# A GNN and attention kernel on one core: the first transfers and the order of the first units rearranged on all engines

## The chip, the core and the metric

The kernel runs on one core of one Trainium2 chip. The metric is the device time in microseconds of one execution. "The time" of a kernel is the median over several executions; details of where time goes come from one further execution that the hardware profiler recorded.

## What is computed

There are 16 graphs of 512 nodes with 128 features, each with a 0/1 adjacency matrix. Three layers of a gated graph network (a matrix product with the layer's weight, a sum over neighbours, a GRU cell), a layer norm, then a graph attention layer and another layer norm. Cut to what matters:

```python
A = (adj != 0).astype(x.dtype); h = x
for i in range(3):
    m = einsum('bnd,de->bne', h, weight[i])
    aggr = einsum('bst,bsd->btd', A, m)
    h = gru_cell(aggr, h, w_ih, w_hh, b_ih, b_hh)   # r, z: sigmoid; n = tanh(i_n + r*h_n)
x = layernorm(x + h)
g = x @ W; s1 = g @ a1; s2 = g @ a2
e = leaky_relu(s1[:, :, None] + s2[:, None, :], 0.2)
att = softmax(where(adj > 0, e, -9e15), axis=1)
out = layernorm(x + elu(einsum('bij,bjo->bio', att, g)))
```

## The kernel before, in words

The state of a graph is kept transposed, 128 features by 512 nodes, in `hT`. Each fp32 operand is split in a high part (rounded on ScalarE) and a low part (the difference, made by VectorE or GpSimd), and a product is made of three matmuls (`split_product`, L502). The layer weight is folded into the GRU's input weight once at the start: `fold_weights(k)` (L516) makes `w_ih` times weight k on TensorE, `fold_high` and `fold_low` split it into `wc_hi` and `wc_lo`.

A unit is a pair (graph g, layer k). Its work: `aggregate(g, k)` sums the neighbours' states with 8 matmuls into the bank `p_agg` (graph 0, layer 0 does it in four slices, `aggregate_first(s)`, one for each quarter of the adjacency as it is loaded); `agg_part` on ScalarE and then on VectorE splits the result; `hidden_r`, `hidden_n`, `hidden_z` are three matmuls each from the state, `message_r`, `message_n`, `message_z` three each from the aggregate; `gate_r`, `gate_z`, `gate_n`, `gate_hn` on ScalarE are the tanh and scaling; `make_t1`, `make_t2`, `make_d`, `make_e`, `make_h` on VectorE make the new state; `high_h` (ScalarE) and `low_h` (GpSimd) split it; `turn_h` transposes it into the one bank `p_nat`, and `high_nat`, `low_nat` split that for the next layer's aggregate. `make_edge(g)` on VectorE turns the loaded integers into the 0/1 matrix. After layer 2 `turn_h3` and `add_x` give the input of the first layer norm; `products`, `sum_dots`, `scale_dots`, `spread_s1` give s1 and s2; `leaky`, `mask_tile`, `exp_tile` the softmax; `attend` and `times_w` the attention product and its weight; `elu_min`, `elu_exponent`, `make_elu`, `add_elu` the elu; `node_stats`, `moments`, `root` and `normalize` both layer norms.

Nothing schedules at run time. Each engine has one written list of calls (`@block.sync`, `.gpsimd`, `.tensor`, `.scalar`, `.vector`), and semaphores between them. The list of the first units is written out; then a loop over t from 4 to 13 runs units (t-1, 1), (t, 0), (t-1, 2) and attention of graph t-3; then the last units are written out again. `UNITS` and `PLACE` give the order in which units finish, which the semaphore counts are built on. SP starts all transfers of x, xT, adjacency and results in its own list, ScalarE (ACT) those of the weights: first `w_hh` (192 KB), then the three layer weights and `w_ih` in one piece (384 KB), the bias columns (4 KB), and the attention weight in two layouts (128 KB).

`adj_in` is one buffer: the load of the next adjacency waits until the edge matrix has been made. `x_nat` is one buffer too: the load of x of the next graph waits for `low_x`. TensorE starts with 12 matmuls on the identity (`spin`, L510), whose results nobody reads.

Of the kernel before, what the change touches and what calls it, by code (L numbers as in the profile page):

```python
# [6 lines left out]
def gnn_gat_kernel(nc, x, x_T, adj, adj_T, weights, cols_in, out):  # L7
# [4 lines left out]
    B, P, NT, D = x.shape  # L12
# [12 lines left out]
    UNITS += [(t - k, k) for t in range(3, B - 1) for k in (2, 1, 0)]  # L25
    UNITS += [(B - 3, 2), (B - 1, 0), (B - 2, 1), (B - 1, 1), (B - 2, 2), (B - 1, 2)]
# [10 lines left out]
    with ctx:  # L37
# [102 lines left out]
        w_in = sem("w_in")  # L140
        gw_in = sem("gw_in")
# [99 lines left out]
        def _(sp):  # L241
# [101 lines left out]
        def _(pool):  # L343
# [9 lines left out]
            def root(b, which):  # L353
# [77 lines left out]
            low_h(0, 0)  # L431
            low_h(1, 0)
            low_x(2)
            low_h(0, 1)
            low_xT(2)
            low_h(1, 1)
            products(0)
            root(0, 0)
            low_xT(3)
            low_h(2, 0)  # L440
            low_x(3)
# [4 lines left out]
            root(1, 0)  # L446
            add_elu(0)
# [3 lines left out]
            for t in range(4, 13):  # L451
                b = t - LAG
                low_xT(t + 1)
                root(b - 1, 1)
                low_h(t - 1, 1)
                products(b + 1)
                root(b + 1, 0)
                add_elu(b)
# [4 lines left out]
            root(9, 1)  # L463
            low_h(12, 1)
            products(11)
            root(11, 0)
            add_elu(10)
# [3 lines left out]
            root(10, 1)  # L471
            low_xT(15)
            divide_x1(11)
            low_x(15)
            root(12, 0)
            products(12)
# [3 lines left out]
            root(13, 0)  # L480
            products(13)
# [3 lines left out]
            root(11, 1)  # L485
            add_elu(12)
            divide_x1(13)
            products(14)
            root(14, 0)
            root(15, 0)  # L490
            add_elu(13)
            divide_x1(14)
            root(12, 1)
            root(13, 1)
            add_elu(14)
            root(14, 1)
            root_half(0)
# [3 lines left out]
        def _(pe):  # L501
# [13 lines left out]
            def fold_weights(k):  # L515
                if k == 0:  # L516
                    pe.wait_ge(w_in, 16)
# [166 lines left out]
            spin(p_z, 12)  # L684
            fold_weights(0)
            fold_weights(1)
            aggregate_first(0)
            fold_weights(2)
            aggregate_first(1)
            aggregate_first(2)  # L690
            aggregate_first(3)
            hidden_r(0, 0)
            hidden_n(0, 0)
            message_r(0, 0)
            message_n(0, 0)
            hidden_z(0, 0)
            hidden_n(1, 0)
            message_z(0, 0)
            hidden_r(1, 0)
            aggregate(1, 0)  # L700
            hidden_z(1, 0)
            turn_h(0, 0)
            fold_a()
            message_r(1, 0)
            message_z(1, 0)
            message_n(1, 0)
# [3 lines left out]
            hidden_n(0, 1)  # L710
            turn_h(1, 0)
            message_r(0, 1)
            message_z(0, 1)
            message_n(0, 1)
            aggregate(1, 1)
            hidden_r(1, 1)
            hidden_n(1, 1)
            hidden_z(1, 1)
            message_r(1, 1)
            turn_h(0, 1)  # L720
            message_n(1, 1)
            message_z(1, 1)
            aggregate(0, 2)
            hidden_n(0, 2)
            hidden_r(0, 2)
            hidden_z(0, 2)
            message_r(0, 2)
            message_z(0, 2)
            message_n(0, 2)
            aggregate(2, 0)  # L730
            hidden_r(2, 0)
            hidden_n(2, 0)
            turn_h(1, 1)
# [6 lines left out]
            hidden_r(1, 2)  # L740
            hidden_n(1, 2)
            message_r(1, 2)
            hidden_z(1, 2)
            turn_h(2, 0)
# [1094 lines left out]
```

## Time and profile before

| | us |
|---|---|
| time, median of 3 executions (429.3 to 430.93) | 430.5 |
| the profiled execution's own time | 430.88 |
| its span, first to last instruction | 429.0 |
| TensorE (PE) busy | 407.5 (95%) |
| VectorE (DVE) busy | 383.0 (89%) |
| ScalarE (ACT) busy | 358.1 (83%) |
| GpSimd (POOL) busy | 224.8 (52%) |

The profile names a line (L556), an engine, an operation, and out<-in by the program's tile names without their buffer numbers. PEld is TensorE's weight load, which overlaps its matmuls. A busy time of matmuls is pipelined: each 128x512 matmul is shown with some 0.39 us and the next starts 0.23 us after it, so the distance of two starts tells the rate. An entry in brackets at the end of a row is the time the engine had been idle before, and who ended that.

### The profile page before, as it was taken

How to read it: one execution, taken by the hardware profiler on the slowest of the kernel's cores; microseconds unless marked ns; L12 is line 12 of the kernel's file. 1: busy time of each engine (PE TensorE's matmuls, PEld its weight loads, DVE VectorE, ACT ScalarE, POOL GpSimd, SP SyncE). 2: the span in 40 equal slices, each digit the busy share in tenths (PEclk: the TensorE clock that was granted, in tenths of full speed). 3: DMA queues.
4: the chain of work that ended last, by engine and by line, in shares of the span. 5: the costliest groups of instructions: out<-in, count | busy, mean ns of one | idle time of the engine just before them, and what ended most of it. 6: DMA issues, size and time to landing. Idle time of an engine off the chain costs nothing.

```text
span 429.0 us, 6720 instructions
## 1 busy us (share of the span) xinstructions
PE 407.5 (95%) x1846; PEld 309.7 (72%) x1846; DVE 383.0 (89%) x855; ACT 358.1 (83%) x711; POOL 224.8 (52%) x250
## 2 busy tenths in 40 slices
PE   7899999999999999999999999999999999899772
PEld 6577777777878687787878787787878777676642
DVE  1768999999999999999999999999999999989854
ACT  2566689798989898998989899998989759888885
POOL 1315164619284673919285573919375463644454
PEclk9999999999999999999999999999999999999988
DMA  7644213416061341516062341526062214020002
GB/s 253 224 179 163 109 50 128 191 50 247 24 241 54 136 160 37 235 49 247 24 229 66 126 165 40 237 49 246 26 216 104 98 24 150 3 97 4 22 1 98
DMA packets 15012, 51.49 MB, mean 120 GB/s; under 512 B 1792, under 2 KB 2304, under 8 KB 11008
## 3 DMA queue, kind: packets, MB, share of 16 engines
q1 hardware_dynamic: 14400, 50.34, 32.7%
q10 hardware_dynamic: 576, 0.73, 0.5%
q8 instruction: 16, 0.26, 0.2%
q14 instruction: 20, 0.16, 0.1%
HBM read 46.86 MB, written 4.19 MB: 119 GB/s over the span
## 4 chain that ended last, share of the span: by engine, by line
PE 84%; DVE 6%; ACT 3%; issue 3%; DMA 2%; POOL 1%; SPq 1%; DVEq 0%; POOLq 0%
PE p_agg L556 20%; PE p_gat L653 11%; PE p_r L503 5%; PE p_z L505 5%; PE p_z L503 5%; PE p_r L504 5%; PE p_r L505 5%; PE p_z L504 5%; PE p_nat L615 5%; PE p_gat L679 3%; PE p_in L503 2%; PE p_hn L503 2%; PE p_in L504 2%; PE p_in L505 2%; PE p_hn L505 2%
## 5 line engine op out<-in xcount | busy, mean ns | idle before, releaser
L556 PE MATMUL p_agg<-edge,nat_lo 128*128 128x512 f32 x188 | 75.6, 402 | 0.6 <-DVE edge L1340 0.5
L556 PE MATMUL p_agg<-edge,nat_hi 128*128 128x512 f32 x188 | 73.7, 392 | 0.0
L399 POOL TENSOR_TENSOR x_div<-x,inv_sum 128x512 f32<-128x512 f32 x15 | 15.6, 1043 | 108.0 <-DVE inv_sum L1440 107.9
L424 POOL TENSOR_TENSOR hT_lo<-hT,hT_hi 128x512 fp32r<-128x512 f32 x32 | 43.0, 1343 | 39.9 <-ACT hT_hi L947 39.9
L653 PE MATMUL p_gat<-prob,x_div 128*128 128x512 f32 x120 | 55.7, 608 | 1.8 <-POOL x_div L399 1.8
L1434 DVE CUSTOM_DVE_ANT_0 prob<-prob,off 128x512 f32<-128x512 f32 x64 | 52.6, 832 | 0.1
L986 ACT ACTIVATE prob<-prob,neg_max 128x512 f32<-128x512 f32 x64 | 46.1, 725 | 1.5 <-DVE neg_max L1434 1.5
L943 ACT ACTIVATE p_in<-p_in,cols 128x512 f32<-128x512 f32 x48 | 32.0, 666 | 13.7 <-DVE p_in L1358 13.5
L389 POOL TENSOR_TENSOR prod<-y,wa_mid 128x1024 f32<-128x1024 f32 x15 | 35.9, 2392 | 13.9 <-DVE y L1391 13.9
L556 PEld LDWEIGHTS p_agg<-edge,nat_lo 128*128 128x128 f32 x188 | 35.3, 188 | 9.3 <-issue 1.8
L653 PEld LDWEIGHTS p_gat<-prob,x_div 128*128 128x128 f32 x120 | 23.2, 194 | 26.0 <-issue 22.7
L1351 DVE SCALAR_TENSOR_TENSOR t<-p_r,hn 128x512 f32<-128x512 f32 x48 | 33.0, 688 | 9.0 <-ACT p_r L930 8.9
L556 PEld LDWEIGHTS p_agg<-edge,nat_hi 128*128 128x128 f32 x188 | 35.4, 188 | 7.7 <-issue 0.2
L930 ACT ACTIVATE p_r<-p_r,half_b 128x512 f32<-128x512 f32 x48 | 31.8, 662 | 9.6 <-PE p_r L505 9.5
L917 ACT ACTIVATE agg_hi<-p_agg 128x512 fp32r<-128x512 f32 x48 | 28.8, 600 | 13.2 <-PE p_agg L556 11.7
L980 ACT ACTIVATE prob<-p_gat,s 128x512 f32<-128x512 f32 x60 | 38.8, 684 | 0.0
L361 POOL TENSOR_TENSOR rstd<-var_eps,minus_half 128x4 f32<-128x4 f32 x31 | 37.9, 1223 | 0.0
L925 ACT ACTIVATE hn<-p_hn,half_b 128x512 f32<-128x512 f32 x48 | 33.1, 689 | 4.2 <-PE p_hn L505 3.8
L1345 DVE TENSOR_TENSOR agg_lo<-p_agg,agg_hi 128x512 fp32r<-128x512 f32 x48 | 33.0, 687 | 3.0 <-ACT agg_hi L917 3.0
L419 POOL TENSOR_TENSOR hT_lo<-hT,hT_hi 128x512 fp32r<-128x512 f32 x16 | 32.7, 2043 | 5.2 <-ACT hT_hi L908 5.2
L1358 DVE TENSOR_TENSOR p_in<-p_in,t 128x512 f32<-128x512 f32 x48 | 33.4, 695 | 1.5 <-DVE t L1351 0.4
L1365 DVE TENSOR_TENSOR p_in<-hT,p_in 128x512 f32<-128x512 f32 x48 | 32.9, 685 | 1.6 <-ACT p_in L943 1.5
(140 smaller groups left out, 1145.2 us busy)
## 6 DMA issues: line engine op xcount, KB each, us to landing
adjT_in<-in_adjT SPq DMA_DIRECT2D x16, 1024.0 KB, 5.5
adj_in<-in_adj SPq DMA_DIRECT2D x15, 1024.0 KB, 4.9
x_nat<-in_x SPq DMA_DIRECT2D x16, 256.0 KB, 2.6
hT<-in_xT SPq DMA_DIRECT2D x16, 256.0 KB, 2.6
x_res<-in_x SPq DMA_DIRECT2D x16, 256.0 KB, 5.1
out<-out_nat SPq DMA_DIRECT2D x15, 256.0 KB, 4.0
adj_in<-in_adj SPq DMA_DIRECT2D x4, 256.0 KB, 7.3
w_all<-in_weights ACTq DMA_DIRECT2D x1, 384.0 KB, 6.0
```

Of the source, the lines that this page charges most:

```text
L361: nc.gpsimd.tensor_tensor(g.rstd[:, which, :], g.var_eps[:, which, :], minus_half[:, :], ALU.pow)\
L389: nc.gpsimd.tensor_tensor(g.prod[:, :, :, :], g.y1[:, :, :].rearrange("p (o s) d -> p o s d", o=1).broadcast_to([P, 2, NT, D]), wa_mid[:, ...
L424: nc.gpsimd.tensor_tensor(hT_lo[g % RING][:, :], hT[g % RING][(k + 1) % 2][:, :], hT_hi[g % RING][:, :].bitcast(f32), ALU.subtract).then_i ...
L503: nc.tensor.matmul(dst, w_lo, r_hi, start=start, stop=False)
L504: nc.tensor.matmul(dst, w_hi, r_lo, start=False, stop=False)
L505: return nc.tensor.matmul(dst, w_hi, r_hi, start=False, stop=stop)
L556: last = nc.tensor.matmul(p_agg[:, :], part[g % RING][:, s * D:(s + 1) * D], edge[g % RING][:, s, :], start=(s == 0 and part is nat_lo), s ...
L653: last = nc.tensor.matmul(gat_bank(b)[:, :], g.x1_div[:, j, :], g.prob[:, j, :], start=(j == 0), stop=(j == NT - 1))
L980: nc.scalar.activation(g.prob[:, j, :], gat_bank(b)[:, :], ACT.Prelu, bias=g.s12[:, 1, j:j + 1], alpha=ALPHA)\
L986: nc.scalar.activation(g.prob[:, j, :], g.prob[:, j, :], ACT.Exp, bias=g.neg_max[:, j:j + 1], scale=-1.0, accum_out=g.col_sum[:, j:j + 1]) ...
L1358: nc.vector.tensor_tensor(n[:, :], n[:, :], t1[:, :], ALU.add).then_inc(t2_made, 1)
L1434: nc.vector.tensor_tensor_reduce(g.prob[:, j, :], g.prob[:, j, :], g.off[:, j, :], -1.0, 3e38, ALU.add, ALU.min, g.neg_max[:, j:j + 1]).th ...
```

## The change

On SP, xT of graph 0 is loaded third instead of fifth, ahead of the adjacency slices 1 to 3. On ACT, the 384 KB piece is divided: the first layer weight (64 KB) and `w_ih` (192 KB) stay at the start as two transfers; the second and third layer weight (128 KB, new semaphore `later_w_in`) and the attention weight go out in `load_later_weights`, which ACT calls after `high_xT(0)`. `fold_weights(1)` and `(2)` wait for `later_w_in`.

The lists of TensorE, ScalarE, VectorE and GpSimd are reordered from the start up to units (2, 1) and (3, 0); the loop and the last units keep their order. `root` is divided: the negated mean and the shift are in a new `shift`, called behind `root` (in one place, for graph 0, two calls later), so the order is variance, power, negated mean, shift. New waits are added on VectorE (`make_t1` on `t2_made`; `add_x`, `moments`, `make_off` for graphs from 2 on), and on ScalarE (`elu_min` from graph 2 on). The arithmetic is the same. The two lines that build `UNITS` give the same list.

```diff
             load_first_adj(0)
+            load_xT(0)
             load_first_adj(1)
             load_first_adj(2)
-            load_xT(0)
             load_first_adj(3)
...
             def fold_weights(k):
                 if k == 0:
-                    pe.wait_ge(w_in, 16)
+                    pe.wait_ge(w_in, 32)
+                else:
+                    pe.wait_ge(later_w_in, 16)
...
             act.dma_start(w_all[:, WHH:GWT], weights[:, WHH:GWT]).then_inc(whh_in, 16)
-            act.dma_start(w_all[:, W0:WHH], weights[:, W0:WHH]).then_inc(w_in, 16)
+            act.dma_start(w_all[:, W0:W0 + D], weights[:, W0:W0 + D]).then_inc(w_in, 16)
+            act.dma_start(w_all[:, WIH:WHH], weights[:, WIH:WHH]).then_inc(w_in, 16)
             act.dma_start(cols[:, :], cols_in).then_inc(cols_loaded, 16)
-            act.dma_start(w_all[:, GWT:GW + D], weights[:, GWT:GW + D]).then_inc(gw_in, 16)
+
+            def load_later_weights():
+                act.dma_start(w_all[:, W0 + D:WIH], weights[:, W0 + D:WIH]).then_inc(later_w_in, 16)
+                act.dma_start(w_all[:, GWT:GW + D], weights[:, GWT:GW + D]).then_inc(gw_in, 16)
...
                 pool.wait_ge(var_made[which], b + 1)
                 nc.gpsimd.tensor_tensor(g.var_eps[:, which, :], g.mv[:, which, :, 1], eps[:, :], ALU.add)\
                     .then_inc(eps_added[which], 1)
-                nc.gpsimd.tensor_tensor(g.minus_mean[:, which, :], g.mv[:, which, :, 0], minus_one[:, :], ALU.mult)\
-                    .then_inc(mean_negated[which], 1)
                 pool.wait_ge(eps_added[which], b + 1)
                 nc.gpsimd.tensor_tensor(g.rstd[:, which, :], g.var_eps[:, which, :], minus_half[:, :], ALU.pow)\
                     .then_inc(rstd_made[which], 1)
+
+            def shift(b, which):
+                g = attention(b)
+                nc.gpsimd.tensor_tensor(g.minus_mean[:, which, :], g.mv[:, which, :, 0], minus_one[:, :], ALU.mult)\
+                    .then_inc(mean_negated[which], 1)
                 pool.wait_ge(mean_negated[which], b + 1)
                 pool.wait_ge(rstd_made[which], b + 1)
...
             def elu_min(b):
                 act.wait_ge(gat_done, b + 1)
+                if b >= 2:
+                    act.wait_ge(y2_made, b - 1)
...
                 dve.wait_ge(r_tanh, PLACE[g, k] + 1)
+                if PLACE[g, k] >= 1:
+                    dve.wait_ge(t2_made, PLACE[g, k])
...
             def add_x(b):
                 dve.wait_ge(h3_turned, b + 1)
+                if b >= 2:
+                    dve.wait_ge(x1_made, b - 1)
...
                 dve.wait_ge(stats_made[which], b + 1)
+                if b >= 2:
+                    dve.wait_ge((x1_made, out_made)[which], b - 1)
...
                 dve.wait_ge(adjT_loaded, 16 * (b + 1))
+                if b >= 2:
+                    dve.wait_ge(masked, NT * (b - 1))
```

Of the new order, three places. First TensorE, from the warm-up to the gate products of unit (0, 0). `edge0`, `nat_lo0` and `nat_hi0` are the adjacency and x of graph 0, a pair of them one slice of the aggregate; `p_gat<-w_all` and `p_nat<-w_all` are folds; `hT_hi0` and `hT_lo0` are the parts of xT of graph 0. Before:

```order
L510 MATMUL p_z<-ident 128x128 x12
L520 MATMUL p_gat<-w_all 128x384
L520 MATMUL p_nat<-w_all 128x384
L538 MATMUL p_agg<-edge0,nat_lo0 128x512
L538 MATMUL p_agg<-edge0,nat_hi0 128x512
L520 MATMUL p_gat<-w_all 128x384
```

Then the other three slices, and the first gate product. Now:

```order
L529 MATMUL p_z<-ident 128x128 x12
L559 MATMUL p_agg<-edge0,nat_lo0 128x512
L559 MATMUL p_agg<-edge0,nat_hi0 128x512
L541 MATMUL p_gat<-w_all 128x384
L522 MATMUL p_r<-hT_hi0,whh_lo 128x512
L523 MATMUL p_r<-hT_lo0,whh_hi 128x512
L524 MATMUL p_r<-hT_hi0,whh_hi 128x512
L559 MATMUL p_agg<-edge0,nat_lo0 128x512
L559 MATMUL p_agg<-edge0,nat_hi0 128x512
```

The first slice comes before the first fold, and the gate products from xT stand between the slices; behind these rows come n, slice 2, fold 1, slice 3, z, fold 2 and the messages.

ScalarE from the start. `nat_hi0<-x_nat` is the high part of x, `hT_hi0<-hT00` that of xT, `whh_hi` that of `w_hh`, `wc_hi` those of the folds. Before:

```order
L890 DMA w_all<-in_weights 128x384
L891 DMA w_all<-in_weights 128x768
L892 DMA cols<-in_cols 128x8
L893 DMA w_all<-in_weights 128x256
L899 ACT_TABLE_LOAD
L899 ACTIVATE nat_hi0<-x_nat 128x512
L1038 ACTIVATE wc_hi<-p_gat 128x384
L908 ACTIVATE hT_hi0<-hT00 128x512
L1038 ACTIVATE wc_hi<-p_nat 128x384
L1033 ACTIVATE whh_hi<-w_all 128x384
```

Now:

```order
L911 DMA w_all<-in_weights 128x384
L912 DMA w_all<-in_weights 128x128
L913 DMA w_all<-in_weights 128x384
L914 DMA cols<-in_cols 128x8
L924 ACT_TABLE_LOAD
L924 ACTIVATE nat_hi0<-x_nat 128x512
L1060 ACTIVATE whh_hi<-w_all 128x384
L933 ACTIVATE hT_hi0<-hT00 128x512
L917 DMA w_all<-in_weights 128x256
L918 DMA w_all<-in_weights 128x256
L1065 ACTIVATE wc_hi<-p_gat 128x384
```

The copy of `w_hh` is now second, and two transfers are issued behind the copy of xT.

VectorE from the start; `edge0` rows are the slices of the first adjacency, `agg_lo` is the split of the first aggregate. Before:

```order
L1333 TENSOR_SCALAR edge0<-adj_in 128x512
L1506 TENSOR_TENSOR wc_lo<-p_gat,wc_hi 128x384
L1333 TENSOR_SCALAR edge0<-adj_in 128x512 x3
L1506 TENSOR_TENSOR wc_lo<-p_nat,wc_hi 128x384
L1511 TENSOR_TENSOR whh_lo<-w_all,whh_hi 128x384
L1345 TENSOR_TENSOR agg_lo<-p_agg,agg_hi 128x512
```

Now:

```order
L1547 TENSOR_TENSOR whh_lo<-w_all,whh_hi 128x384
L1361 TENSOR_SCALAR edge0<-adj_in 128x512 x3
L1542 TENSOR_TENSOR wc_lo<-p_gat,wc_hi 128x384
L1361 TENSOR_SCALAR edge0<-adj_in 128x512
L1552 TENSOR_TENSOR both_b<-cols 128x2
```

`whh_lo` is first instead of sixth, and the bias rows are made before the aggregate is split.

## Rows read from the trace of the kernel before

**Rows 1.** Steady window: length, busy of PE, PEld, DVE, ACT, POOL, clock, DMA share, GB/s.
```profile
144.60:168.80 24.20, 24.20 (x112) 18.57 (x111) 23.30 (x52) 22.10 (x45) 14.21 (x16) 1.00 0.37 131
```

**Rows 2.** The chain of waits that ended last, by engine.
```profile
PE 84%; DVE 6%; ACT 3%; issue 3%; DMA 2%; POOL 1%; SPq 1%; DVEq 0%; POOLq 0%
```

**Rows 3.** Timeline of the head, all engines: start us, us, engine, line.
```profile
1.65 4.85 PE L510 MATMUL p_z<-ident 128*128 128x128 f32 x24 [1.65 <-POOL eps L350]
...
6.87 0.43 DVE L1333 TENSOR_SCALAR edge<-adj_in 128x512 fp32r<-128x512 int32 x1 [6.87 <-DMA adj_in<-in_adj]
...
10.60 0.63 ACT L908 ACTIVATE hT_hi<-hT 128x512 fp32r<-128x512 f32 x1 [1.91 <-DMA hT<-in_xT]
...
11.24 0.43 DVE L1333 TENSOR_SCALAR edge<-adj_in 128x512 fp32r<-128x512 int32 x1 [1.17 <-DMA adj_in<-in_adj]
11.30 1.50 POOL L419 TENSOR_TENSOR hT_lo<-hT,hT_hi 128x512 fp32r<-128x512 f32 x1 [5.03 <-ACT hT_hi L908]
11.51 0.51 ACT L1033 ACTIVATE whh_hi<-w_all 128x384 fp32r<-128x384 f32 x1
...
11.72 0.50 PE L538 MATMUL p_agg<-edge,nat_lo 128*128 128x512 f32 x1 [0.55 <-DVE edge L1333]
...
12.11 1.11 DVE L1511 TENSOR_TENSOR whh_lo<-w_all,whh_hi 128x384 fp32r<-128x384 f32 x1
...
13.28 0.50 PE L503 MATMUL p_r<-hT_hi,whh_lo 128*128 128x512 f32 x1 [0.82 <-DVE whh_lo L1511]
```

**Rows 4.** DMA: third on SP, x of graph 1, xT alone later; landings; one window.
```profile
L261 SPq DMA_DIRECT2D adj_in<-in_adj x1: 423/423/423, 1.6 to 1.6; - x1
...
DMA to landing us min/median/max: 7.2/7.2/7.2
...
DMA to landing us min/median/max: 6.2/6.2/6.2
...
DMA to landing us min/median/max: 2.9/2.9/2.9
...
7.25:9.30 2.05, 2.02 (x6) 1.05 (x6) 0.62 (x3) 0.49 (x1) 0.00 (x0) 1.00 1.05 377
```

**Rows 5.** Windows before the first attention product and in the head; two holes of TensorE.
```profile
23.23:49.10 25.87, 25.58 (x115) 20.02 (x114) 20.29 (x34) 16.95 (x30) 8.99 (x6) 1.00 0.38 149
49.10:72.87 23.77, 23.50 (x107) 18.50 (x108) 22.59 (x45) 20.78 (x42) 9.95 (x10) 1.00 0.24 78
...
6.50:10.25 3.75, 2.94 (x9) 1.71 (x10) 1.75 (x4) 0.49 (x1) 0.00 (x0) 1.00 1.04 373
...
27.55 0.47 PE L503 MATMUL p_r<-hT_hi,whh_lo 128*128 128x512 f32 x1 [0.15 <-issue]
...
59.48 0.65 PE L644 MATMUL p_gat<-ident,s 128*128 128x128 f32 x4 [0.16 <-DVE s L1418]
```

**Rows 6.** Timeline: last matmul of aggregate (1, 0), its split, the next message.
```profile
21.33 0.39 PE L556 MATMUL p_agg<-edge,nat_hi 128*128 128x512 f32 x1
...
22.39 0.69 DVE L1345 TENSOR_TENSOR agg_lo<-p_agg,agg_hi 128x512 fp32r<-128x512 f32 x1 [0.70 <-ACT agg_hi L917]
...
23.23 0.47 PE L503 MATMUL p_r<-agg_hi,wc_lo 128*128 128x512 f32 x1
```

**Rows 7.** Timeline of VectorE: t1, t2 which needs it, edge which doesn't need t2.
```profile
16.86 0.69 DVE L1351 SCALAR_TENSOR_TENSOR t<-p_r,hn 128x512 f32<-128x512 f32 x1 [1.72 <-ACT p_r L930]
17.58 0.70 DVE L1358 TENSOR_TENSOR p_in<-p_in,t 128x512 f32<-128x512 f32 x1
...
18.19 1.22 DVE L1340 TENSOR_SCALAR edge<-adj_in 128x2048 fp32r<-128x2048 int32 x1
```

**Rows 8.** Timeline of TensorE: the same identity matmuls near the end.
```profile
400.83 3.51 PE L510 MATMUL p_in<-ident 128*128 128x128 f32 x30
```

**Rows 9.** VectorE's waits from 144.6 to 265 us: total, times, longest.
```profile
DVE t L1351 <- ACT p_r L930: 2.0, 5, 0.4
DVE nat_lo L1385 <- ACT nat_hi L952: 0.9, 5, 0.2
```

More of the change, by code:

```diff
@@ L24, in gnn_gat_kernel @@
     UNITS = [(0, 0), (1, 0), (0, 1), (1, 1), (0, 2), (2, 0)]
-    UNITS += [(t - k, k) for t in range(3, B - 1) for k in (2, 1, 0)]
-    UNITS += [(B - 3, 2), (B - 1, 0), (B - 2, 1), (B - 1, 1), (B - 2, 2), (B - 1, 2)]
+    UNITS += [(t - k, k) for t in range(3, 15) for k in (2, 1, 0)]
+    UNITS += [(13, 2), (15, 0), (14, 1), (15, 1), (14, 2), (15, 2)]
     PLACE = {unit: i for i, unit in enumerate(UNITS)}
@@ L431, in _ @@
             low_h(0, 0)
+            low_x(2)
             low_h(1, 0)
-            low_x(2)
+            low_xT(2)
             low_h(0, 1)
-            low_xT(2)
             low_h(1, 1)
+            low_xT(3)
             products(0)
+            low_x(3)
             root(0, 0)
-            low_xT(3)
             low_h(2, 0)
-            low_x(3)
+            shift(0, 0)
             divide_x1(0)
@@ L446, in _ @@
             root(1, 0)
+            shift(1, 0)
             add_elu(0)
@@ L463, in _ @@
             root(9, 1)
+            shift(9, 1)
             low_h(12, 1)
@@ L466, in _ @@
             root(11, 0)
+            shift(11, 0)
             add_elu(10)
@@ L471, in _ @@
             root(10, 1)
+            shift(10, 1)
             low_xT(15)
@@ L489, in _ @@
             root(14, 0)
+            shift(14, 0)
             root(15, 0)
+            shift(15, 0)
             add_elu(13)
@@ L493, in _ @@
             root(12, 1)
+            shift(12, 1)
             root(13, 1)
+            shift(13, 1)
             add_elu(14)
             root(14, 1)
+            shift(14, 1)
             root_half(0)
@@ L684, in _ @@
             spin(p_z, 12)
+            aggregate_first(0)
             fold_weights(0)
+            hidden_r(0, 0)
+            aggregate_first(1)
+            hidden_n(0, 0)
+            aggregate_first(2)
             fold_weights(1)
-            aggregate_first(0)
+            aggregate_first(3)
+            hidden_z(0, 0)
             fold_weights(2)
[L689 to L693, printed above, removed]
             message_r(0, 0)
+            message_z(0, 0)
             message_n(0, 0)
-            hidden_z(0, 0)
+            hidden_z(1, 0)
             hidden_n(1, 0)
-            message_z(0, 0)
             hidden_r(1, 0)
             aggregate(1, 0)
-            hidden_z(1, 0)
+            fold_a()
             turn_h(0, 0)
-            fold_a()
             message_r(1, 0)
+            message_n(1, 0)
             message_z(1, 0)
-            message_n(1, 0)
+            hidden_n(0, 1)
             aggregate(0, 1)
@@ L756, in _ @@
             hidden_r(3, 0)
+            hidden_z(3, 0)
             hidden_n(3, 0)
-            hidden_z(3, 0)
+            message_n(3, 0)
             message_r(3, 0)
-            message_n(3, 0)
+            message_z(3, 0)
             turn_h(2, 1)
-            message_z(3, 0)
             attend(0)
@@ L1046, in _ @@
             high_x(0)
+            high_whh()
+            high_xT(0)
+            load_later_weights()
             fold_high(0)
-            high_xT(0)
+            gate_hn(0, 0)
+            agg_part(0, 0)
             fold_high(1)
-            high_whh()
+            high_x(1)
+            high_xT(1)
+            gate_r(0, 0)
+            gate_z(0, 0)
             fold_high(2)
-            high_xT(1)
-            agg_part(0, 0)
-            gate_hn(0, 0)
-            high_x(1)
-            gate_r(0, 0)
             gate_n(0, 0)
             gate_hn(1, 0)
-            gate_z(0, 0)
             agg_part(1, 0)
             high_nat(0, 0)
+            high_h(0, 0)
             gate_r(1, 0)
-            high_xT(2)
-            high_h(0, 0)
+            keep_wa()
+            high_x(2)
+            gate_z(1, 0)
             gate_n(1, 0)
-            gate_z(1, 0)
+            gate_hn(0, 1)
             agg_part(0, 1)
-            gate_hn(0, 1)
+            high_h(1, 0)
             high_nat(1, 0)
             gate_r(0, 1)
-            high_h(1, 0)
+            high_xT(2)
             gate_z(0, 1)
             gate_n(0, 1)
-            high_x(2)
             agg_part(1, 1)
@@ L1085, in _ @@
             gate_r(0, 2)
+            high_x(3)
+            high_xT(3)
             high_h(1, 1)
@@ L1579, in _ @@
             make_t2(0, 2)
-            center_wa()
+            make_edge(3)
             make_d(0, 2)
             agg_part(2, 0)
+            low_nat(1, 1)
             make_e(0, 2)
             make_h(0, 2)
-            low_nat(1, 1)
             make_t1(2, 0)
+            add_x(0)
             make_t2(2, 0)
-            add_x(0)
             node_stats(0, 0)
```

82 lines of the change are left out of this document (42 added, 40 removed).

## The prediction

> **What bounds the kernel now.** A window of the steady stretch comes first [rows 1]: of 24.20 us TensorE is busy for all 24.20, VectorE for 23.30, ScalarE for 22.10; three windows behind it read the same. The chain of waits agrees: 84% of it is TensorE [rows 2]. From 72.87 us (the first attention product) to about 345 us TensorE never waits, so a microsecond saved before 72.87 us is one off the end, as long as nothing else becomes the bound. The change edits only the order before that point, and some waits everywhere.
>
> The timeline of the head [rows 3] shows: the warm-up matmuls end at 6.5 us, TensorE waits for the weights, then 0.55 us for the last slice of adjacency (landed 11.22), then 0.82 for `whh_lo`. That subtraction starts only at 12.11, since the ScalarE copy ahead of it (11.51) stands behind four others, and not for its weights, which were the first transfer on ACT. At 13.28 the first gate product starts. Edge 1 costs a further 0.5 us at 19.66.
>
> From 23.23 to 72.87 us [rows 5] TensorE should need: 7 aggregates of 8 matmuls 0.23 apart (1.84), 15 groups of nine gate matmuls (2.09), 6 turns and a spread of 0.44: 47.3 us. It took 25.87+23.77=49.6. So 2.3 us lie in small holes of 0.2 to 0.4 where it goes from one job to the next (27.55 and 59.48 are two of them).
>
> **The head, step by step.** Everything hangs on when xT of graph 0 has landed. Before, it was fifth in SP's queue and ScalarE took it at 10.60 [rows 3]. Now it is third. The DMA that was third was issued at 1.63 and landed 7.2 later, at 8.83 [rows 4]. Beside it ACT's queue had 192+384+4+128=708 KB; now 452, the other 256 come later. At the 377 GB/s of that stretch [rows 4] this is 0.7 us less: 8.1. The low bound is 7.1 (the first slice landed at 6.87, less 0.4 for the shorter weights, plus 0.6, the distance from 10.6 to 11.2 of the last two landings); the high bound is 8.83. I take 8.1, worked from the row that is nearest in place.
>
> The Trainium skill, page DMA: Bandwidth & Descriptors, section Issuing engines are not separate DMA queues, says that transfers started by different engines run on the same 16 DMA engines and interleave. By that rule what is taken off ACT's queue makes SP's faster, as the 0.7 has it. Were the two queues served apart, xT would land at 8.8 as the third transfer did, and the sum would be -0.9.
>
> With xT at 8.1 ScalarE copies it (0.6) and GpSimd subtracts (1.50) [rows 3], so the first gate product starts at 8.1+2.15=10.25. `whh_lo` is out of the way: its copy (0.51) follows x (done 4.9), and VectorE is through by 6.5 even at 1.11 us. From 10.25 TensorE runs r (0.7), slice 1 (0.46), n (0.7), slice 2 (0.46), fold 1 (0.7), slice 3 (0.46): the aggregate is issued by 13.73. The slices are no limit: the last was there at 11.22 and has less in front. From the issue end of an aggregate (21.33+0.23) to agg_lo's end (23.08) and the next matmul it is 1.57 us [rows 6]; z and fold 2 (1.4) lie under it. So message r starts at 15.3. Before, the same work (three hidden groups, three folds, four slices) would have been through at 13.28+9x0.233=15.38. Gain there: 0.1. TensorE's idle time from 8.3 to 10.25 is new, and swallows what the removed waits (0.55+0.82) give.
>
> Then 18 matmuls (4.2 us) and 0.2 for the z bank (its tanh, 0.69, comes after message z), so aggregate (1,0) starts at 19.7. Edge 1 must be ready: r tanh ends 1.5 after message r starts, t1 2.2, t2 3.0, edge 4.25 [rows 6, 7], that is 19.55; its load is issued when slice 3 is done, no later than before, and then it was there by 18.19 [rows 7], a bound above the need of 18.3. Behind that aggregate stand only fold_a and a turn (0.9 us), where 1.6 us covered the 1.57 of the split: 0.65 of waiting comes back. Message (1,0) starts at 19.7+1.84+1.57=23.1 against 23.23. **Head: -0.1 us**; with the bounds of xT, one to one, +0.6 to -1.1.
>
> **From 23 to 73 us.** I followed the new order with the durations of [rows 6, 7] (ScalarE 0.6 to 0.7, VectorE 0.6 apart or 0.72 where one takes the other's result, a GpSimd subtraction 1.3). The n product of (0,1) now stands before its aggregate and needs the low part of h (0,0): turn done at 22.7, two ScalarE copies, 1.3 on GpSimd, so 25.2, which is when TensorE arrives; no hole. Before message (0,1) h and the split are through when the turn ends: the 0.4 around 27.55 goes. Before aggregate (0,2), 0.25: low_nat is ready as message r ends. To message (2,0), 0.35. Then z of (1,2) comes before n and covers its split, and the scaled dots are made one VectorE step (0.6) sooner, so spread_s1 doesn't wait at 59.48: 0.5. Sum 1.5; none to all of the 2.3 is possible. VectorE was busy 22.59 of 23.77 in the second half [rows 5], which is why I don't take more.
>
> **The rest.** Splitting `root` puts a short negation behind the power: rstd comes sooner by one small instruction, POOL is at 14.2 of 24.2 [rows 1]: nothing. The issue of two DMAs on ACT stands before fold_high(0), for which nobody waits until message r: nothing. The added waits: 7 an iteration on VectorE (three t1, one y1, two moments, one off) and one on ScalarE, all on events an iteration old: 0. Tail: same order; the new elu and moments waits are on steps long done: 0, bounds -0.3 to +0.3.
>
> **Sum**: -0.1-1.5=-1.6 us. The profiled execution took 430.88 (span 429.0), so 429.3; it is 0.4 above the median of the three, so 428.9 against that. I say **429.1**.
>
> **Rivals.**
> (1) **More is gained**: xT lands at 7.1 to 7.6 and the holes close. For: landings 0.6 apart later in the head. Against: no row has a third landing so early. Gain 2.2 to 3.3: 428.3 to 427.2. Chance 0.33.
> (2) **The late weights are late**, and fold 1 holds slice 3 behind it. They are issued after the copy of xT, at 8.8; a 256 KB load alone landed in 2.9, one in the crowd (x of graph 1) took 6.2 [rows 4]. That is 11.7 to 15.0 against 12.6, where TensorE wants them. At 15.0 it costs 2.4: 431.5. Their ring is empty, so I lean to the early end. If VectorE instead gives back the 1.5 of the middle, it ends alike, at 430.6. Chance 0.12.
> (3) **The array falls to its lower clock** in the thinner head. The first 24 matmuls took 4.85 us [rows 3], where at the spacing of the same matmuls later ((3.51-0.275)/29=0.112) [rows 8] they would take 2.7, so they ran at 1.2 GHz and the later at 2.4. TensorE now works some 1.2 us between 6.5 and 10.25; before it was busy 2.94 there [rows 5] and stayed up. Another stretch like the first costs 2.1: 431.2. Chance 0.03. The Trainium skill, page TensorE: Matmul & The Clock Gate, section Why this matters for your kernels, warns of idle gaps between bursts of matmuls; by that rule this order is the worse one. No hole of the trace was long enough to test it.
> (4) **Slower**: the added waits take VectorE's time. A VectorE instruction follows one that it doesn't need by 0.61, one that it needs by 0.72 [rows 7], so a wait costs 0 to 0.12. VectorE has 24.20-23.30=0.9 an iteration, of which it waits 0.58 for others ((2.0+0.9)/5) [rows 9]. It becomes the bound above (0.9-0.58)/7=0.05 a wait; at 0.12 an iteration grows by 0.5, ten of them by 5: 434. Over 0.5% slower it needs 0.10. For: waits of VectorE on its own results are new in three places. Against: what they wait for is long done. Chance 0.07. The Trainium skill, page VectorE: DVE Perf Modes, section The DRAIN you can't avoid, says of semaphores after each of eight copies that "the semaphore costs nothing extra here"; by that rule this rival is worth 0. The 0.11 between the two spacings shows a wait that is really held, not one that is already met, so the trace neither bears it out nor speaks against it.
>
> **Numbers.** Forecast (gain 0.7 to 2.1) 0.45. Faster by over 0.5% (2.15 us, about what a measurement of this kernel can tell from no change) is rival 1: 0.33. Rival 4 is slower: 0.07. The rest is within: 0.60. The range 427.2 to 431.2 reaches over rivals 1 to 3 but for their ends and leaves out rival 4.
>
> **What would show it.** First gate product at about 10.3 us instead of 13.28, with TensorE idle for 2 us before; message r at 15.3; aggregate (1,0) at 19.7; message (1,0) at 23.1; the first attention product at 71.3 instead of 72.87; iterations of 24.2 as before; the tail as long as before. Wrong, if fold 1 waits for a DMA (rival 2), if 512-column matmuls stand over 0.4 us apart before 20 us (rival 3), if iterations are over 24.3 us (rival 4), or if more than 1 us is gained in the first 23 us (rival 1).

## The result, and the profile after

| | before | after |
|---|---|---|
| median of 20 executions | 430.71 | 428.24 |
| fastest and slowest | 429.04, 433.63 | 426.21, 431.99 |
| ratio of after to before, 95% interval | | 0.9946 [0.9929, 0.9964] |
| profiled execution, span | 430.88, 429.0 | 431.33, 429.5 |
| granted TensorE clock over that span | 0.992 | 0.985 |

The change makes the kernel 0.54% faster, 2.5 us between the medians. 429.1 had been forecast, with a range from 427.2 to 431.2, so the measured 428.24 lies inside it. But the gain of 2.5 is above the 0.7 to 2.1 of the forecast and belongs to rival 1, whose cause (an xT at 7.1 to 7.6 and closed holes) did not come either. By the profile hardly any of my reasons carried the gain: that the number fell into the range is luck.

The profiled execution of after is one of its slowest: of the 20, those at a mean clock of 0.995 or 0.996 took 426.2 to 427.4, those at 0.991 or 0.992 took 427.4 to 429.1, and those from 0.985 to 0.989 took 429.1 to 432.0. So the two spans can't be subtracted; stretch has to be set against stretch. The ratios here and below are not the quotients of the medians (for e5 further down that would be 0.9930 and not 0.9917), so a difference of 0.001 or 0.002 between two ratios says nothing.

Windows of after, in the columns of [rows 1] (length, busy time of PE, PEld, DVE, ACT, POOL, granted clock, DMA share, GB/s):

```profile
9.90:13.10 3.20, 3.19 (x8) 2.52 (x9) 1.81 (x9) 0.00 (x0) 0.00 (x0) 0.52 0.59 180
...
144.60:168.80 24.20, 24.20 (x112) 18.55 (x111) 23.28 (x52) 22.07 (x45) 14.21 (x15) 1.00 0.36 131
...
361.00:380.00 19.00, 19.00 (x84) 14.05 (x83) 17.90 (x43) 17.26 (x35) 8.52 (x8) 1.00 0.20 69
406.00:412.00 6.00, 5.14 (x6) 2.18 (x7) 4.73 (x16) 4.84 (x11) 5.64 (x9) 0.50 0.00 0
```

Windows of before for the two last of these stretches:

```profile
361.00:380.00 19.00, 17.08 (x74) 12.24 (x73) 18.11 (x40) 15.39 (x32) 8.12 (x8) 1.00 0.17 63
406.00:412.00 6.00, 4.35 (x6) 1.82 (x7) 5.17 (x18) 5.62 (x14) 5.75 (x9) 0.72 0.00 1
```

Three things stand there. The steady iteration takes 24.20 us as before [rows 1]. The array ran the first gate products at 0.52 of its clock, near the lower of its two levels. And between 361 and 380 us TensorE is busy for all 19.00 us, where it was for 17.08: 1.92 us that TensorE no longer waits, in a stretch whose order the change leaves as it was.

Timeline of the head of after (start, duration, engine, line; in brackets the idle time before and who ended it):

```profile
7.79 0.63 ACT L933 ACTIVATE hT_hi<-hT 128x512 fp32r<-128x512 f32 x1 [2.53 <-DMA hT<-in_xT]
8.31 0.91 PE L541 MATMUL p_gat<-w_all 128*128 128x384 f32 x2 [0.43 <-DMA w_all<-in_weights]
8.50 1.26 POOL L423 TENSOR_TENSOR hT_lo<-hT,hT_hi 128x512 fp32r<-128x512 f32 x1 [2.22 <-ACT hT_hi L933]
...
9.91 0.64 PE L522 MATMUL p_r<-hT_hi,whh_lo 128*128 128x512 f32 x1 [0.68 <-POOL hT_lo L423]
...
10.34 0.63 PE L523 MATMUL p_r<-hT_lo,whh_hi 128*128 128x512 f32 x1
...
16.59 0.47 PE L522 MATMUL p_r<-agg_hi,wc_lo 128*128 128x512 f32 x1
...
21.28 0.40 PE L577 MATMUL p_agg<-edge,nat_lo 128*128 128x512 f32 x1
...
24.77 0.47 PE L522 MATMUL p_r<-agg_hi,wc_lo 128*128 128x512 f32 x1 [0.62 <-DVE agg_lo L1373]
```

The loads and the first gate product came as forecast (9.91 against 13.28 in [rows 3]). But two matmuls in a row then start 0.43 us apart, not 0.23, the message comes at 16.59, and TensorE is 1.54 us later at message (1,0) than before (24.77 against the 23.23 of [rows 6]).

Timeline of the middle of after:

```profile
38.70 1.60 DVE L1571 TENSOR_SCALAR wa_mid<-wa,wa_mv 128x128 f32<-128x128 f32 x2
38.73 1.28 POOL L428 TENSOR_TENSOR hT_lo<-hT,hT_hi 128x512 fp32r<-128x512 f32 x1 [3.69 <-ACT hT_hi L972]
...
40.22 0.68 DVE L1415 TENSOR_TENSOR nat_lo<-p_nat,nat_hi 128x512 fp32r<-128x512 f32 x1
...
41.00 0.47 PE L577 MATMUL p_agg<-edge,nat_lo 128*128 128x512 f32 x1 [0.68 <-issue]
```

Here VectorE centres the attention vectors while GpSimd makes a low part of h, and the low part that aggregate (0,2) needs is late by what the centring took too long. The hole before that aggregate is 0.68 us.

And the tail, where the 1.92 us went. Timeline in before:

```profile
364.43 0.66 ACT L930 ACTIVATE p_r<-p_r,half_b 128x512 f32<-128x512 f32 x1
...
365.54 0.69 DVE L1351 SCALAR_TENSOR_TENSOR t<-p_r,hn 128x512 f32<-128x512 f32 x1 [0.50 <-ACT p_r L930]
...
366.59 0.20 POOL L365 TENSOR_TENSOR shift<-minus_mean,rstd 128x4 f32<-128x4 f32 x1
366.74 2.40 POOL L389 TENSOR_TENSOR prod<-y,wa_mid 128x1024 f32<-128x1024 f32 x1
...
366.88 2.81 DVE L1434 CUSTOM_DVE_ANT_0 prob<-prob,off 128x512 f32<-128x512 f32 x1
...
370.83 0.68 DVE L1345 TENSOR_TENSOR agg_lo<-p_agg,agg_hi 128x512 fp32r<-128x512 f32 x1
...
371.66 0.47 PE L503 MATMUL p_in<-agg_hi,wc_lo 128*128 128x512 f32 x1 [1.92 <-DVE agg_lo L1345]
```

The same in after:

```profile
365.75 0.66 ACT L955 ACTIVATE p_r<-p_r,half_b 128x512 f32<-128x512 f32 x1
...
366.50 0.69 DVE L1381 SCALAR_TENSOR_TENSOR t<-p_r,hn 128x512 f32<-128x512 f32 x1
...
367.83 0.68 DVE L1470 CUSTOM_DVE_ANT_0 prob<-prob,off 128x512 f32<-128x512 f32 x1
...
367.98 0.59 POOL L369 TENSOR_TENSOR shift<-minus_mean,rstd 128x4 f32<-128x4 f32 x1
...
368.53 2.86 POOL L393 TENSOR_TENSOR prod<-y,wa_mid 128x1024 f32<-128x1024 f32 x1
```

Before, t1 of unit (14,1) starts 0.45 us after ScalarE's tanh ended (365.09). VectorE is idle there; each of the other 47 t1 follows the later of its tanh and VectorE's own last work within 0.12. So GpSimd's products of graph 13 start 0.14 us ahead of VectorE's mask tile 2 of graph 12, the tile takes 2.81 us instead of 0.68, the low part of the aggregate behind it is late, and TensorE waits 1.92. After, t1 does not lag (0.09), the tile goes first, and it is GpSimd that waits: its small shift takes 0.59 instead of 0.20. That is the theory that the experiments test. The rivals: the earlier loads, the new order, the split root. A stretched tile alone would not have told: of before's 64 tiles eleven others took 1.3 to 1.7 us, all of them between 85 and 328 us, where TensorE never waits.

### The profile page after: what moved, and what is told of

It is laid out like the page before. It is cut to its first block, busy times and chain, and to the rows that moved or that the text cites. A ratio compares the mean times of both kernels' runs of the same rounds, so it can differ in the third digit from the quotient of the medians.

```text
span 429.5 us, 6777 instructions
## 1 busy us (share of the span) xinstructions
PE 410.0 (95%) x1846; PEld 311.8 (73%) x1846; DVE 382.5 (89%) x855; ACT 358.4 (83%) x711; POOL 224.3 (52%) x250
## 4 chain that ended last, share of the span: by engine, by line
PE 83%; DVE 7%; issue 3%; POOL 2%; ACT 2%; DMA 2%; SPq 0%; DVEq 0%; POOLq 0%; ACTq 0%
PE p_agg L577 18%; PE p_gat L674 11%; PE p_r L522 5%; PE p_z L522 5%; PE p_r L523 5%; PE p_z L524 5%; PE p_z L523 5%; PE p_r L524 5%; PE p_nat L636 4%; PE p_gat L700 3%; PE p_hn L522 3%; PE p_hn L524 2%; PE p_hn L523 2%; PE p_in L522 2%; PE p_in L524 2%
## 5 line engine op out<-in xcount | busy, mean ns | idle before, releaser
L428 POOL TENSOR_TENSOR hT_lo<-hT,hT_hi 128x512 fp32r<-128x512 f32 x32 | 43.8, 1369 | 42.1 <-ACT hT_hi L972 42.1
L674 PE MATMUL p_gat<-prob,x_div 128*128 128x512 f32 x120 | 57.0, 620 | 1.9 <-POOL x_div L403 1.9
L1470 DVE CUSTOM_DVE_ANT_0 prob<-prob,off 128x512 f32<-128x512 f32 x64 | 50.5, 799 | 0.1
L423 POOL TENSOR_TENSOR hT_lo<-hT,hT_hi 128x512 fp32r<-128x512 f32 x16 | 30.3, 1896 | 9.8 <-ACT hT_hi L933 9.7
```

What stands on the lines that cost most here:

```text
L428: nc.gpsimd.tensor_tensor(hT_lo[g % RING][:, :], hT[g % RING][(k + 1) % 2][:, :], hT_hi[g % RING][:, :].bitcast(f32), ALU.subtract).then_i ...
L674: last = nc.tensor.matmul(gat_bank(b)[:, :], g.x1_div[:, j, :], g.prob[:, j, :], start=(j == 0), stop=(j == NT - 1))
L1470: nc.vector.tensor_tensor_reduce(g.prob[:, j, :], g.prob[:, j, :], g.off[:, j, :], -1.0, 3e38, ALU.add, ALU.min, g.neg_max[:, j:j + 1]).th ...
```

## The experiments

Each kernel ran in five rounds beside the kernel before on the same chip.

**e1: warm-up matmuls in the new head.**

```diff
             aggregate_first(0)
+            spin(p_z, 2)
             fold_weights(0)
+            spin(p_z, 5)
             hidden_r(0, 0)
```

> The changed kernel with 2 more identity matmuls before fold 0 and 5 behind it, in the two holes where TensorE waits in the head (nobody reads their results). Theory C (the clock falls in the new hole of some executions and costs up to 2 us): no execution with a mean granted clock under 0.990, the median falls by 1 to 1.5 us against the changed kernel, to a ratio to before of 0.991 to 0.992, and the spread of the executions shrinks to under 3 us (5.8 before). Theory N (the spread is noise, the hole costs only its own length): ratio 0.9946 as for the changed kernel, or up to 0.3 us worse if the added matmuls stand in the way of the first gate product.

Measured: 427.21 (426.11 to 428.61), ratio 0.9917 [0.9889, 0.9945]. Window of its head:

```profile
9.90:13.10 3.20, 3.20 (x15) 2.45 (x14) 1.60 (x8) 0.69 (x1) 0.00 (x0) 1.00 0.69 179
```

The clock stays up, message r starts at 14.83, message (1,0) at 23.02, the first attention product at 71.74. The same head at a fallen clock has its message r 1.4 to 1.8 us later (16.25 in e6, 16.59 in after). The interval overlaps that of the change (0.9929 to 0.9964), so that e1 is faster than the change is not shown; e11 takes it up.

**e2: the change with xT of graph 0 back in fifth place.**

```diff
             load_first_adj(0)
-            load_xT(0)
             load_first_adj(1)
             load_first_adj(2)
+            load_xT(0)
```

> The changed kernel with xT of graph 0 back in fifth place of SP's queue. If the place of xT carries the head one to one: it lands at about 9.9 to 10.2 instead of 7.75, first gate product at 12.1 to 12.4 instead of 9.9, ratio 0.9946 plus 2.2/430 = 0.9997, within 0.1%. If the clock is what counts, the longer hole makes it fall in nearly every execution: another 0.5 to 1 us, ratio 1.001 to 1.002. If the order of the engines alone makes the gain: unchanged at 0.995.

Measured: 432.02 (431.03 to 433.19), ratio 1.0026 [1.0007, 1.0044]. TensorE waits 2.57 us for the low part of xT until 11.97, and from 11 to 17 us the clock is at the lower level:

```profile
9.00:11.00 2.00, 0.40 (x2) 0.00 (x0) 0.43 (x1) 0.82 (x2) 0.44 (x1) 0.83 0.68 248
11.00:17.00 6.00, 5.03 (x11) 3.85 (x12) 1.43 (x7) 0.99 (x2) 0.82 (x1) 0.50 0.72 254
```

The new order needs the early xT: without it all of the tail's gain and more is lost. That doesn't make the early xT a gain over before, whose order does other work meanwhile.

**e3: the change with its weights in one piece again** (one 384 KB load of ACT; the attention weight right behind the bias rows).

> The changed kernel with the weights loaded as before: layer weights and w_ih in one transfer of 384 KB, the attention weight early. By the byte count 256 KB come back beside xT: it lands 0.5 to 0.7 us later (8.3 to 8.5) and the weights for fold 0 at about 7.2 instead of 8.25, so ratio 0.9946 plus up to 0.0016. If loading in parts costs more than it gives (small rows, two issues on ScalarE): no change or up to 0.3 us faster.

Measured: 428.76 (427.24 to 429.97), ratio 0.9943 [0.9921, 0.9964]; first gate product at 10.19 instead of 9.91, the first attention product at 72.8. The 0.3 us between the two profiles is less than the 0.5 by which this product differs among the runs with xT third and divided weights (9.56 in e6, 10.05 in e11), so no worth of dividing the weights is shown.

**e4: the change without its added waits** (those on t1, the residual sum, moments, off and the ELU minimum).

```diff
-                if b >= 2:
-                    dve.wait_ge((x1_made, out_made)[which], b - 1)
```

> The changed kernel without the added waits (t2 before t1, y2 before the elu, x1, out and mask before y1, moments and off). If waits that are already met cost nothing: ratio as the changed kernel, 0.9946 within 0.001, and steady iterations of 24.2 us. If each costs 0.05 us or more on VectorE: at least 1 us faster, ratio 0.992 or less.

Measured: 431.55 (430.81 to 433.11), ratio 1.0030 [1.0009, 1.0050]. The waits that I had costed at nothing, or as a loss, carry all of the gain. In this profile the order, the loads and the split root are worth nothing up to the message of (14,1), at 363.41 against 363.44 before. The tail is as in before:

```profile
366.80 2.40 POOL L393 TENSOR_TENSOR prod<-y,wa_mid 128x1024 f32<-128x1024 f32 x1
366.85 2.90 DVE L1460 CUSTOM_DVE_ANT_0 prob<-prob,off 128x512 f32<-128x512 f32 x1
...
371.71 0.47 PE L522 MATMUL p_in<-agg_hi,wc_lo 128*128 128x512 f32 x1 [2.01 <-DVE agg_lo L1371]
```

One thing is not as in before: behind this wait, from 373.1 to 376.5 us, the granted clock is 0.51, where it stays at 1.00 in before. So from the message of (14,1) to that of (15,2) e4 took 27.8 us (before 25.9, after 23.9), and its loss is the wait and, in this profile, the slower clock behind it.

**e5: the kernel before, with one wait that settles who goes first.**

```diff
             def products(b):
                 g = attention(b)
                 pool.wait_ge(y1_made, b + 1)
+                if b == 13:
+                    pool.wait_ge(masked, 51)
```

> The kernel before; GpSimd alone waits, ahead of the products of graph 13, until VectorE has taken mask tile 2 of graph 12. Port theory (the gain of the change in the tail is nothing but which of the two starts first at 366.8 us): the mask tile takes 0.7 instead of 2.81 us, TensorE's 1.92 us wait at 371.7 is gone, the message of unit (15,2) starts 1.9 us sooner, and the whole kernel takes 428.7, ratio 0.9955. Rival (the other engines take the 1.9 us back later, or the clock falls for another reason): the wait is gone and the ratio is 0.998 to 1.000. Second rival (VectorE's 2.81 us has nothing to do with GpSimd): the tile still takes 2.8 us and the ratio is 1.000.

Measured: 428.04 (426.7 to 429.94), ratio 0.9917 [0.9887, 0.9948]. VectorE and GpSimd:

```profile
365.15 0.69 DVE L1353 SCALAR_TENSOR_TENSOR t<-p_r,hn 128x512 f32<-128x512 f32 x1 [0.49 <-ACT p_r L932]
...
366.48 0.68 DVE L1436 CUSTOM_DVE_ANT_0 prob<-prob,off 128x512 f32<-128x512 f32 x1
...
367.31 2.73 POOL L391 TENSOR_TENSOR prod<-y,wa_mid 128x1024 f32<-128x1024 f32 x1 [0.91 <-DVE neg_max L1436]
```

t1 still lags (the rows show 0.49 of idle time before it), but the tile goes first and takes 0.68, GpSimd waits 0.91, and TensorE's wait is gone. From the message of (14,1) to that of (15,2) it is 363.05 to 386.83, 23.8 us, where before took 25.9 (363.44 to 389.35). The ratio is lower than the 0.9955 I had expected; at the same mean clock (0.991) its executions took 428.0 to 428.4 and those of before beside it 430.4 to 431.0, so the wait is worth some 2.5 us. The port theory is right, and one wait on the kernel before does what the whole change does. The Trainium skill, page SBUF — State Buffer, section SBUF: two separate sides, says that VectorE and GpSimd share a port pair as an exclusive lock, which a VectorE instruction with two inputs in SBUF contends for when GpSimd reads SBUF, and that whichever starts first holds it for the whole instruction. The mask tile has two such inputs (`prob`, `off`). The rows agree in the main: behind a 2.40 us product that began 0.14 ahead and ended at 369.14, the tile ended at 369.69. The other way round, in after, GpSimd's shift began 0.15 behind the tile and ended at 368.57, by when the tile was done (368.51). In e5 the product starts late because of the added wait, which says nothing of the lock.

**e6: e4 with the same wait of GpSimd.**

> The change without its added waits (431.55 us, ratio 1.003 in its run), plus the one wait of GpSimd ahead of the products of graph 13. Port theory: back to the change's own time or a little under it, 428.5 to 429.0, ratio 0.995, so that one wait stands for all that were added on VectorE and ScalarE. Rival (the added waits also do something in the steady iterations or the other parts of the tail): 430 or more, ratio above 0.998.

Measured: 428.64 (428.32 to 429.09), ratio 0.9934 [0.9908, 0.9959], so 2.9 us below e4 and level with the change, although the clock fell in the head of its profile. The 2.9 is more than the 2.01 us wait of e4's profile; the slower clock behind that wait, which e6's profile does not show, adds to it. The wait of one engine stands for all that were added.

**e7: the kernel before, with the added wait of t1 alone.**

```diff
                 dve.wait_ge(r_tanh, PLACE[g, k] + 1)
+                if PLACE[g, k] >= 1:
+                    dve.wait_ge(t2_made, PLACE[g, k])
```

> The kernel before, with only the wait of VectorE's t1 on the t2 before it. If this wait alone moves the 0.4 us stall of t1(14,1) away, the mask tile starts at 366.4 ahead of GpSimd's products, and the kernel takes 428.7 (ratio 0.995) with the order, the loads and the split of root as they were. If another of the added waits does it, the stall and the 1.9 us wait stay and the ratio is 1.000. If each t1 pays for the wait (0.1 us each, 48 of them, as in my fourth rival), it is above 1.003.

Measured: 430.60 (428.56 to 432.28), ratio 0.9983 [0.996, 1.0005]. The lag and the collision stay (the tile takes 2.83 us at 366.66). It isn't this wait, and 47 of them cost nothing that shows.

**e8: a candidate**: e1, with `center_wa` behind `make_edge(2)` and the wait of GpSimd.

> A candidate: the change, with warm-up matmuls on either side of fold 0, with the centring of wa moved behind make_edge(2) on VectorE so that it does not stand beside GpSimd's low part of h, and with the wait of GpSimd ahead of the products of graph 13. Theory (small holes of the head came from the centring that took 1.60 instead of 0.48 us at 38.70): aggregate (0,2) starts 0.7 us sooner than in the run with warm-up matmuls alone (38.6 against 39.26), the first attention product at 71.0 against 71.7, and the kernel takes 426.5, ratio 0.990. Rival (the hole moves to another job before 72 us): 427.2 as before, ratio 0.9917.

Measured: 429.07 (427.49 to 430.79), ratio 0.9946 [0.9927, 0.9965]. The centring now takes 0.48 us, aggregate (0,2) starts at 38.91, and the hole comes back three microseconds later, larger:

```profile
41.88 0.47 PE L524 MATMUL p_r<-hT_hi,whh_lo 128*128 128x512 f32 x1 [0.89 <-DVE t L1385]
```

The first attention product is at 73.14 instead of 71.74. Part of that is no effect of the centring: e11 has e1's head and middle and reached that product at 72.69. From message (1,0) on, which takes the head out, e8 took 49.8 us, e11 49.3 and e1 48.7. The rival is right: t1 now stands behind the edges and the centring on VectorE, so what is moved off one path lands on the next.

**e9: the kernel before, with the added wait of moments alone** (the two lines that e4 shows as removed).

> The kernel before, with only the added wait of VectorE's moments (on the step of the graph one earlier). It stands two instructions ahead of the t1 of unit (14,1) that stalls 0.45 us, on moments(13,0). If it is this wait that moves the stall, t1 follows ScalarE's tanh within 0.1 us, mask tile 2 of graph 12 starts ahead of GpSimd's products and takes 0.7 us, TensorE's 1.92 us wait goes, ratio 0.992 to 0.995. If not: mask tile 2.8 us, wait kept, ratio 1.000.

Measured: 428.52 (427.34 to 430.04), ratio 0.9939 [0.9919, 0.9959]:

```profile
365.15 0.69 DVE L1351 SCALAR_TENSOR_TENSOR t<-p_r,hn 128x512 f32<-128x512 f32 x1
...
365.88 0.70 DVE L1358 TENSOR_TENSOR p_in<-p_in,t 128x512 f32<-128x512 f32 x1
...
366.49 0.68 DVE L1436 CUSTOM_DVE_ANT_0 prob<-prob,off 128x512 f32<-128x512 f32 x1
...
367.18 2.87 POOL L389 TENSOR_TENSOR prod<-y,wa_mid 128x1024 f32<-128x1024 f32 x1
```

This is the one. t1 doesn't lag, the tile is first, and the two added lines give the change's whole ratio. What the wait asks for, a step of the graph before, was long done; with it in place the lag is gone.

**e10: the kernel before, with all of the added waits.**

> The kernel before, with all of the added waits (t1, x plus residual, moments, off on VectorE, the ELU minimum on ScalarE), order, loads and root as before. Theory (the gain of the change is the tail's collision, and the waits alone avoid it): as the kernel before with GpSimd's one wait, 428.0 to 428.8, ratio 0.992 to 0.995, no wait of TensorE at 371.7. Rival (it needs the waits and the new order or the split root together): 430.7, ratio 1.000, and mask tile 2 of graph 12 takes 2.8 us.

Measured: 427.25 (427.05 to 428.29), ratio 0.9914 [0.99, 0.9929]. With the order, the loads and the root of before, this is no slower than the change (0.9946 [0.9929, 0.9964]); the intervals just touch, on different chips.

**e11: e1 with the wait of GpSimd.**

> The change with warm-up matmuls on either side of fold 0, plus the wait of GpSimd ahead of the products of graph 13, which here should find its event already there within 0.1 us. Theory: as with the warm-up matmuls alone (427.2, ratio 0.9917), the head at full clock, no collision in the tail. Rival (GpSimd's wait costs the tail something, or the 427.2 was the luck of few runs): 428.2 or more, ratio 0.994.

Measured: 428.64 (426.7 to 430.4), ratio 0.9942 [0.9921, 0.9963]. The head keeps its clock and the tail has no collision, but the medians differ by 1.4 us from e1, much of it by the clock: of its eight executions two ran at 0.988 (430.2, 430.4) and two at 0.994 (426.7, 427.3), where four of e1's six ran at 0.995 (426.1 to 427.5). The rival's 428.2 is met. Its first half is not: GpSimd's product starts 0.83 us behind the mask tile's start, in e1 0.69, and ends 3.56 behind it in both. The second half has support: up to graph 13 the two kernels give every engine the same work, and yet the first attention product came at 72.69 here and at 71.74 in e1, message r at 15.18 and 14.83. So part of e1's 427.21 was luck; how much stays open.

**e12: a second candidate**: e5 with xT third, and whh copied and subtracted first.

> Another candidate: the kernel before with its own order, GpSimd's wait ahead of the products of graph 13, xT of graph 0 third in SP's queue, and the copy and the low part of whh done first, where ScalarE and VectorE stand idle. Theory: the first gate product no longer waits for whh_lo and starts at 12.0 instead of 12.9 to 13.3, aggregate (1,0) at 18.4 to 18.8 instead of 19.3 to 19.7, and this 0.8 us stays to the end: 427.2, ratio 0.990. Rival (another wait takes its place: agg_lo at 13.8, edge 1 at its load's time, 18.2 or later): 428.0, ratio 0.992, as with the GpSimd wait alone.

Measured: 427.85 (426.97 to 429.82), ratio 0.9927 [0.9907, 0.9947]. The first gate product starts at 12.41, but aggregate (1,0) at 19.45, having waited 0.98 for its edges (0.52 in before):

```profile
14.77 0.69 ACT L927 ACTIVATE hn<-p_hn,half_b 128x512 f32<-128x512 f32 x1 [1.56 <-DVE half_b L1521]
...
16.64 0.69 DVE L1353 SCALAR_TENSOR_TENSOR t<-p_r,hn 128x512 f32<-128x512 f32 x1 [1.71 <-ACT p_r L932]
...
19.45 0.47 PE L558 MATMUL p_agg<-edge,nat_lo 128*128 128x512 f32 x1 [0.98 <-DVE edge L1342]
```

The bias rows stand behind the split of the aggregate on VectorE, so ScalarE's first step is held until 14.77, and the edges of graph 1 stand behind t1. It is not told apart from e5.

No run beat both kernels by more than the waits do. The lowest ratios are e10's 0.9914 and e1's and e5's 0.9917.

## Why the prediction was right in number and wrong in reasons

**xT and the first gate product: right.** xT landed by 7.79 us (8.1 forecast), the gate product started at 9.91 (10.25), 9.56 to 10.19 in the other six runs with the new order and xT third. The late weights were there in time: fold 1 didn't wait (rival 2 didn't come).

**The head, -0.1: right at full clock, and rival 3 came in part of the executions.** Message r (15.3 forecast) stood at 15.31 in e3 and 15.08 in e4, message (1,0) (23.1) at 23.48 and 23.26, with the 0.62 us wait for the split that I had as 0.65. In after, e2 and e6 the clock fell to 0.52, 0.57 and 0.57 between 9.90 and 13.10; in e3 and e4 it did not. That is three profiles of five with the new head, e2 with its late xT among them. The six profiles with the old order of the head (before, e5, e7, e9, e10, e12) show 1.00 there, and so do the three with warm-up matmuls in the new one (e1, e8, e11). The rival's price was 2.1; after against e3 it was 1.3 at message r (16.59 against 15.31). The failed step is its chance of 0.03. I had written that no hole of the trace was long enough to test it, and then gave it 3 in 100 all the same; what no row tests deserved a larger chance. Nor is it the length of a hole that tells: in after no hole between 6.5 and 9.91 us was longer than 0.68, in e3 one was 1.60 and in e4 one 1.37, and those two kept the clock.

**The middle, -1.5: wrong.** From message (1,0) to the first attention product (at 72.71 in before; the 72.87 of the prediction is 0.16 late) before took 49.5 us, after 49.4 (24.77 to 74.13), e3 and e11 49.3, e1 48.7. The step "low_nat is ready as message r ends" failed: the centring of VectorE took 1.60 us where 0.48 is its time alone, since GpSimd's low part ran beside it. spread_s1 still waited in after, also where I had said that it wouldn't. I followed each engine by its own durations and didn't look at which pairs of VectorE and GpSimd instructions fall together. Old holes went, and new ones took their place. Only e1 gained, 0.8 us, and e11 with the same middle did not.

**Added waits, 0, and the tail, "the same order: 0, bounds -0.3 to +0.3": wrong by 2 us, and this is the gain.** I costed the waits by what they hold, and was right in that: the iteration is 24.20 (rival 4 fell, and e7 shows nothing for its 47 waits). What I didn't see is that a wait that holds nothing can still shift a stall. And I stopped reading at 345 us, where TensorE stops being always busy: the 1.92 us wait at 371.66 stood in the trace of before, and so did the tile of 2.81 us, where the next longest took 1.73. Had it been in the sum, an estimate from that row would have been -1.9.

**The sum.** At equal clocks after is about 2.5 us faster: executions at 0.994 to 0.996 took 426.2 to 427.4, and before's at 0.994 in the runs beside e1 and e5 took 429.1 to 429.7. The tail gives 2.0 of it: from the message of (14,1) to that of (15,2) after took 23.9 us instead of 25.9. Where the other 0.5 comes from is not shown; e5 and e9 have it too (e9's profile is 2.4 shorter than before's at nearly the same mean clock), without the new order and loads. I had -1.6 from the head and the middle; their share is about nothing (message (14,1) starts at 363.43 in e3 and 363.41 in e4, at 363.44 in before), and a loss of 1.3 where the clock falls (364.77 in after).

**Where the clocks differ.** By the profiles, much of the spread comes from the end. From 406 to 412 us the granted clock is 1.00 in e10's profile (427.24) and 0.80 in e9's, and e9's last product starts at 419.03 instead of 417.81: 1.2 us between kernels that differ by waits alone. In before it was 0.72, in after 0.50. Whether the change shifts how often this happens can't be told: only profiles show where the clock fell.

**What stays open.** What the lag of t1 is. The profile's DMA view shows one packet of the instruction queue q14 some 0.6 to 1.0 us behind the start of the lagging t1; in before:

```profile
q14 instruction: 1, 0.01, 1.0%
```

That is the stretch from 365 to 367.2 us. The same packet is there in all six profiles in which t1(14,1) lags (before, e4, e5, e6, e7, e12), and in none of the eight in which it doesn't (after, e1, e2, e3, e8, e9, e10, e11): there the nearest one before t1 stands 6 to 8 us ahead of it, in e9 at 359.3. The wait of t1 left the number of instructions at 6720, that of moments made it 6747. So I take it that VectorE crosses a seam of its instruction stream there, and that added instructions shift the seam to where nobody waits. No run moved the seam by itself, by instructions that wait for nothing, so this is argued, not shown. Nor is it shown which engine q14 feeds. The split root and the order of GpSimd were not tried alone; e4 and e10 bound what all of order, loads and root give: nothing that shows.

## What to carry to other kernels

Read the trace to its end before pricing a change that claims to touch the start: look in every stretch for an instruction that takes several times its usual duration (here 2.81 us instead of 0.7), for who holds it, and for whether the engine that is the bottleneck waits behind it. Here VectorE and GpSimd met within 0.14 us, the order in which they started was an accident worth 2 us, and a wait on GpSimd, which had time, made it certain, at no cost that showed. And when a change has many parts, try its dullest part alone on the old kernel: here two lines of waits were the whole of it.

## What the runs showed of the hardware that I had not expected

- A lag of 0.45 us of VectorE, with its input there and nothing else to do, stood at the same instruction in six of 14 profiles. With already met waits ahead of moments it was gone (e9), with 47 ahead of t1 it stayed (e7).
- VectorE beside GpSimd: a mask tile took 2.81 us instead of 0.68 behind a product that started 0.14 sooner, and a pair of small centring steps 1.60 instead of 0.48 beside a 1.28 us subtraction. With the tile first the product took 2.72 to 2.87 instead of 2.40.
- In the new head TensorE's clock fell to its lower level in three profiles of five; with seven short identity matmuls more it stayed up in three of three. How busy TensorE was just before doesn't tell the two apart: from 6.50 to 9.90 us it was busy for 2.07 us in after, where the clock fell, and for 1.60 in e3 and 1.61 in e4, where it didn't.
